# Attention over edges: gathers in a ring of five groups, larger attribute pieces, and another order of the work in a group

### What does this kernel compute?

```python
x_norm = _layernorm(x, ln_g, ln_b)
q = x_norm @ Wq.T + bq
k = x_norm @ Wk.T + bk
v = x_norm @ Wv.T + bv
dk = jax.nn.silu(edge_attr @ Wdk.T + bdk)
dv = jax.nn.silu(edge_attr @ Wdv.T + bdv)
attn = jnp.sum(q[dst] * k[src] * dk, axis=1)
attn = jax.nn.silu(attn) * _cosine_cutoff(edge_weight)
msg = v[src] * dv * attn[:, None]
agg = jax.ops.segment_sum(msg, dst, num_segments=x.shape[0])
out = agg @ Wo.T + bo
```

### What was edited?

- `kv` holds five groups instead of two, with one semaphore for each of them; a group's gather waits for the messages five groups back.
- TensorE picks q first in each group and multiplies the attributes second. VectorE adds before it marks, and makes the 0/1 picks after the weights; ScalarE copies the sums before it marks, and the four silus of a group stay together.
- The split goes by 2 pieces of 832 columns to a chunk: one buffer for the raw piece in place of two, and four stores at the end of the chunk's split (high and low together) in place of eight behind each pair of pieces.
- `total` is cleared in `attention_inputs` and not in `attention_edges`.

```diff
-SPLIT_COLS = 416
-SPLIT_PIECES = 32
+SPLIT_COLS = 832
+SPLIT_PIECES = 16
...
             def split_attr(c):
                 for r in range(2):
-                    for b in range(2):
-                        at = c * (4 * SPLIT_COLS) + (attr_split * SPLIT_PIECES + 2 * r + b) * SPLIT_COLS
-                        sp.dma_start(attr_raw[:, b, :], io["attr_t"][:, bass.ds(at, SPLIT_COLS)]).then_inc(attr_in[b], 16)
-                    for b in range(2):
-                        sp.wait_ge(attr_rest, c * 4 + 2 * r + b + 1)
...
-                        for part, (of, done) in enumerate(((attr_high, high_stored), (attr_low, low_stored))):
-                            for half in range(2):
-                                sp.dma_start(
-                                    io["attr_parts"][part * ATTR:(part + 1) * ATTR,
-                                                     bass.ds(at + half * (EDGES_P // 2), SPLIT_COLS)],
-                                    of[half * ATTR:(half + 1) * ATTR, b, :]).then_inc(done[b], 16)
+                    at = c * (2 * SPLIT_COLS) + (attr_split * SPLIT_PIECES + r) * SPLIT_COLS
+                    sp.dma_start(attr_raw[:, :], io["attr_t"][:, bass.ds(at, SPLIT_COLS)]).then_inc(attr_in, 16)
+                    sp.wait_ge(attr_rest, c * 2 + r + 1)
+                    sp.sem_inc(tick, 1)
+                for r in range(2):
+                    at = c * (2 * SPLIT_COLS) + (attr_split * SPLIT_PIECES + r) * SPLIT_COLS
+                    for half in range(2):
+                        sp.dma_start(
+                            io["attr_parts"].rearrange("(a f) e -> f a e", a=2)[
+                                :, :, bass.ds(at + half * (EDGES_P // 2), SPLIT_COLS)],
+                            attr_parts[half * ATTR:(half + 1) * ATTR, r, :, :]).then_inc(attr_stored[r], 16)
...
-            kv = sc.sb("kv", [P, U, 2 * D])
+            kv = sc.sb("kv", [P, RING * G, 2 * D])
...
                             nc.gpsimd.indirect_dma_start(
-                                kv[:, m % 2 * G + k, :], None, io["kv"],
+                                kv[:, step, :], None, io["kv"],
                                 bass.IndirectOffsetOnAxis(ap=src_now[:, turn, step:step + 1], axis=0),
-                                bounds_check=NODES_P - 1).then_inc(gathered[m % 2 * G + k], 16)
+                                bounds_check=NODES_P - 1).then_inc(gathered[first], 16)
...
 # TensorE, make(i, m, value): the loop over attr[...] into ps_d moves behind the loop over pick[...] into ps_q
...
                 def turn(g, m, value, more=True):
                     gate(g, m)
+                    copy_later(g, m - 1, value)
                     mark(g, m)
                     if more:
-                        activate(g, m + 1, range(0, 1))
-                    copy_later(g, m - 1, value)
-                    if more:
-                        activate(g, m + 1, range(1, G))
+                        activate(g, m + 1, range(G))
...
-                def turn(g, m, value, picks_on=True, more=True):
-                    pair(g, m)
+                def turn(i, m, value, picks_on=True, more=True):
+                    g = i * BODY
+                    pair(i, m)
                     score_steps(g, m)
-                    if picks_on:
-                        pick_places(g, m + 2)
+                    if value is not None:
+                        add(g, m - 1, value)
                     if more:
                         mark_spots(g, m + 1)
                     weigh(g, m)
-                    if value is not None:
-                        add(g, m - 1, value)
+                    if picks_on:
+                        pick_places(g, m + 2)
                     messages(g, m)
 
-                dve.sem_inc(messaged, 2)
+                dve.sem_inc(messaged, RING)
```

More of the change, by code:

```diff
@@ L717, in aggregate @@
         if attr_split is not None:
-            attr_raw = keep["tables"][:, 0:2 * SPLIT_COLS].rearrange("p (s e) -> p s e", s=2)
-            attr_high, attr_low = keep["attr_parts"][:, 0, :, :], keep["attr_parts"][:, 1, :, :]
-            attr_in, high_stored, low_stored = (sc.sems(n, 2) for n in ("attr_in", "high_stored", "low_stored"))
+            attr_raw, attr_parts = sc.sb("attr_raw", [P, SPLIT_COLS]), keep["attr_parts"]
+            attr_in, attr_stored = sc.sem("attr_in"), sc.sems("attr_stored", 2)
             attr_rounded, attr_rest = sc.sem("attr_rounded"), sc.sem("attr_rest")
@@ L759, in split_attr @@
                 for r in range(2):
-                    for b in range(2):
-                        at = c * (4 * SPLIT_COLS) + (attr_split * SPLIT_PIECES + 2 * r + b) * SPLIT_COLS
-                        sp.dma_start(attr_raw[:, b, :], io["attr_t"][:, bass.ds(at, SPLIT_COLS)]).then_inc(attr_in[b], 16)
-                    for b in range(2):
-                        sp.wait_ge(attr_rest, c * 4 + 2 * r + b + 1)
-                        sp.sem_inc(tick, 1)
-                        at = c * (4 * SPLIT_COLS) + (attr_split * SPLIT_PIECES + 2 * r + b) * SPLIT_COLS
-                        for part, (of, done) in enumerate(((attr_high, high_stored), (attr_low, low_stored))):
-                            for half in range(2):
-                                sp.dma_start(
-                                    io["attr_parts"][part * ATTR:(part + 1) * ATTR,
-                                                     bass.ds(at + half * (EDGES_P // 2), SPLIT_COLS)],
-                                    of[half * ATTR:(half + 1) * ATTR, b, :]).then_inc(done[b], 16)
+                    at = c * (2 * SPLIT_COLS) + (attr_split * SPLIT_PIECES + r) * SPLIT_COLS
[9 more added lines that the diff above has]
+                            attr_parts[half * ATTR:(half + 1) * ATTR, r, :, :]).then_inc(attr_stored[r], 16)
             def move_chunk(c):
@@ L810, in _ @@
             if attr_split is not None:
-                for b in range(2):
-                    sp.wait_ge(high_stored[b], 16 * SPLIT_PIECES + 1)
-                    sp.wait_ge(low_stored[b], 16 * SPLIT_PIECES + 1)
+                for r in range(2):
+                    sp.wait_ge(attr_stored[r], 16 * SPLIT_PIECES + 1)
         @block.vector
@@ L847, in _ @@
                         for r in range(2):
[L848 to L853, removed]
+                            dve.wait_ge(attr_rounded, j * 4 + par * 2 + r + 1)
+                            nc.vector.scalar_tensor_tensor(
+                                attr_parts[:, r, 1, :], attr_raw[:, :], keep["attr_scale"][:, 0:1],
+                                attr_parts[:, r, 0, :], ALU.mult, ALU.subtract).then_inc(attr_rest, 1)
                     dve.wait_ge(free, j * 2 + par + 1)
@@ L871, in _ @@
             if attr_split is not None:
-                for b in range(2):
-                    act.sem_inc(high_stored[b], 1)
-                    act.sem_inc(low_stored[b], 1)
+                for r in range(2):
+                    act.sem_inc(attr_stored[r], 1)
             with act.Fori(0, NODE_TILES // SLOTS) as i:
@@ L884, in _ @@
                         for r in range(2):
[L885 to L891, removed]
+                            act.wait_ge(attr_stored[r], j * 64 + par * 32 + 1)
+                            act.sem_inc(tick, 1)
+                            act.wait_ge(attr_in, j * 64 + (2 * par + r) * 16 + 16)
+                            act.sem_inc(tick, 1)
+                            nc.scalar.activation(attr_parts[:, r, 0, :], attr_raw[:, :], ACT.Identity,
+                                                 scale=keep["attr_scale"][:, 0:1]).then_inc(attr_rounded, 1)
                     act.wait_ge(free, j * 2 + par + 1)
@@ L1331, in attention_inputs @@
         loaded, stored = sc.sems("loaded", SLOTS), sc.sem("stored")
-        consts, normed, gained, shifted, turned, x_ready, multiplied, ready, tick = (
+        consts, normed, gained, shifted, turned, x_ready, multiplied, ready, tick, cleared = (
             sc.sem(n) for n in ("consts", "normed", "gained", "shifted", "turned", "x_ready", "multiplied", "ready",
-                                "tick"))
+                                "tick", "cleared"))
         block = sc.block()
@@ L1445, in _ @@
         def _(pool):
+            nc.gpsimd.memset(keep["total"][:, :, :], 0.0).then_inc(cleared, 1)
             finish_rounds(nc, pool, norm, [(io["kv"], lambda i: result[:, bass.ds(i * SLOTS, SLOTS), :])],
@@ L1466, in attention_edges @@
         same = outer.sb("same", [P, GROUPS])
-        total = outer.sb("total", [P, NODE_TILES + G - 1, D])
+        total = keep["total"]
         q_parts = outer.sb("q_parts", [P, NODE_TILES, 2, D], F16)
@@ L1481, in attention_edges @@
             w_scale = sc.sb("w_scale", [P, 2])
-            high_done, low_done, loaded, weights, cleared, own_sem = (
-                sc.sem(n) for n in ("high_done", "low_done", "loaded", "weights", "cleared", "own"))
+            high_done, low_done, loaded, weights, own_sem = (
```

(44 more changed lines are left out.)

### Where does the old version spend its time?

How to read it: one execution, slowest core, us unless ns; L and a number is a source line. 1 busy time by engine, 2 the same in 40 slices (tenths; PEclk the granted TensorE clock), 3 DMA queues, 4 the chain that set the end, 5 groups by cost and what they waited for, 6 DMA issues and landing times. The chain is left out here.

```text
span 2509.1 us, 46498 instructions
## 1 busy us (share of the span) xinstructions
PE 1823.4 (73%) x9499; PEld 1107.9 (44%) x9500; DVE 1334.4 (53%) x3236; ACT 841.7 (34%) x1595; POOL 569.6 (23%) x572
## 2 busy tenths in 40 slices
PE   4666666976973467859949388887888788855985
PEld 2444443544541333435525245444444454533543
DVE  8777664326111621014768567777777677745006
ACT  1255552001110021102311266666666666622000
POOL 1000000100000100000011365666666666610001
PEclk7666668988996787879979799999999999977997
DMA  2000005975334432232223366766666666665714
GB/s 78 4 0 0 0 0 156 301 222 154 88 94 115 136 91 71 82 107 86 84 76 115 107 185 182 190 187 184 187 183 184 181 186 187 180 221 183 233 44 145
DMA packets 289794, 326.78 MB, mean 130 GB/s; under 512 B 87465, under 2 KB 252219, under 8 KB 289725
## 3 DMA queue, kind: packets, MB, share of 16 engines
q1 hardware_dynamic: 245901, 174.24, 24.2%
q0 software_dynamic: 43840, 151.94, 20.3%
HBM read 251.69 MB, written 74.37 MB: 130 GB/s over the span
## 5 line engine op out<-in xcount | busy, mean ns | idle before, releaser
L1665 POOL DMA_INDIRECT edge_kv<-kv,edge_src_now x440 | 475.0, 1079 | 282.2 <-DVE edge_message L1840 153.5
L916 PE MATMUL agg_sums<-first_adj,agg_parts 128*128 x2400 | 439.1, 348 | 77.5 <-DVE agg_parts L835 58.5
L916 PEld LDWEIGHTS agg_sums<-first_adj,agg_parts 128*128 128x128 f16 x2400 | 241.9, 102 | 279.6 <-issue 123.6
L1743 ACT ACTIVATE edge_d_kv<-edge_ps_d,edges_d_scale 128x512 f32<-128x512 f32 x440 | 275.1, 681 | 4.0 <-PE edge_ps_d L1683 3.7
L1820 DVE TENSOR_TENSOR edge_prod<-edge_ps_q,edge_kv 128x512 f32<-128x512 f32 x220 | 150.8, 689 | 188.6 <-DMA edge_kv<-kv,edge_src_now 140.9
L1715 PE MATMUL edge_ps_m<-edge_message,edge_hot 128*128 128x256 f32 x880 | 239.3, 418 | 6.3
L641 ACT ACTIVATE first_adj<-build_part 128x1200 f32 x136 | 159.1, 1170 | 119.8 <-PE build_part L674 98.1
L1681 PE MATMUL edge_ps_d<-edges_w_high,edge_attr 128*128 128x512 f16 x440 | 172.1, 391 | 16.6 <-issue 10.5
L1715 PEld LDWEIGHTS edge_ps_m<-edge_message,edge_hot 128*128 128x128 f32 x880 | 160.6, 202 | 46.0 <-issue 7.4
L851 DVE SCALAR_TENSOR_TENSOR first_tables<-first_tables,all_attr_scale 128x416 f16<-128x416 f32 x64 | 39.0, 648 | 264.0 <-ACT first_tables L890 264.0
L1682 PE MATMUL edge_ps_d<-edges_w_low,edge_attr 128*128 128x512 f16 x440 | 171.4, 390 | 0.0
(11 more groups left out here) (316 smaller groups left out, 2443.9 us busy)
## 6 DMA issues: line engine op xcount, KB each, us to landing
adj_copy<-first_adj SPq DMA_DIRECT2D x8, 2500.0 KB, 14.0
second_adj<-adj_copy SPq DMA_DIRECT2D x6, 2500.0 KB, 10.1
edge_dst_all<-dst_place SPq DMA_DIRECT2D x110, 128.0 KB
edge_attr<-attr_parts SPq DMA_DIRECT2D x440, 32.0 KB
first_tables<-attr_t POOLq DMA_DIRECT2D x32, 416.0 KB, 5.1
first_tables<-attr_t SPq DMA_DIRECT2D x64, 208.0 KB, 2.5
attr_parts<-first_tables SPq DMA_DIRECT2D x256, 52.0 KB, 1.9
agg_t<-agg_staged SPq DMA_DIRECT2D x64, 200.0 KB, 1.9
```

The costliest lines, as they stand in the source:

```text
L916: last = nc.tensor.matmul(ps[:, par, h, 0:CHUNK], parts[:, s, part, h * P:(h + 1) * P], adj[:, s, bass.ds((j * 2 + par) * CHUNK, CHUNK)], ...
L1665: nc.gpsimd.indirect_dma_start(kv[:, m % 2 * G + k, :], None, io["kv"], bass.IndirectOffsetOnAxis(ap=src_now[:, turn, step:step + 1], axis=0),
L1743: nc.scalar.activation(d_kv[:, m % 2 * G + k, :], ps_d[:, k, :], ACT.Silu, scale=d_scale[:, 0:1]).then_inc(activated, 1)
```

### What were the times without the change?

| what | value |
|---|---|
| time, median of 3 runs | 2507.91 us (2503.16 to 2515.87) |
| the profiled execution: time, span | 2510.66 us, 2509.1 us |
| granted TensorE clock over the span | 0.856 |
| attention over edges, 1440 to 1800 us: busy of 360 us | PE 299.26, DVE 256.07, ACT 232.62, POOL 222.90 |
| the same stretch: granted clock, DMA share | 0.96, 0.68 |
| an aggregation with the split, 700 to 800 us: busy of 100 us | PE 54.31, DVE 11.91, ACT 11.33 |
| clearing `total` (POOL memset, one) | 6.07 us, from 1394.48 us |

### What did the forecast say?

It took VectorE's handshake to hold the attention, then ScalarE's chain (6.1 us per group), and SyncE's queue to pace the split stages. 2508 - 84 (attention) - 44 (split) = 2380; forecast 2385 us, between 2350 and 2430.

### Faster or slower?

New time over old: 0.9224, so faster.

The kernel after takes 2311.97 us (median; 2307.78 to 2323.32) against 2507.26 us before: ratio 0.9224, 95% interval 0.9183 to 0.9266, 195 us less. The forecast was 2385 us.

The account below looks back on a forecast made before the run.

Parts of the forecast that it names:

- the attention over edges: Attention over edges: a group falls from 7.06 to 6.3 us, 110 x 0.76 = 84 us saved.
- the split of the edge attributes: Two stages with the split: 2.5 and 3 us saved per chunk, 8 chunks each, 44 us.
- this mechanism: Attention: with five groups in the ring, VectorE's wait of 1.27 us per group for gathered rows should vanish.
- TensorE and GpSimd alone need 5.9 and 5.5 us a group: Attention: TensorE's busy time gives 5.9 us per group, and GpSimd alone needs about 5.5 us.
- ScalarE's chain from score to score takes 6.1 us, with jitter 6.3: Attention: ScalarE's chain from score to next score, estimated from durations, leaves 6.1 us; with some jitter a group takes 6.3.
- The split gives 2.5 us a chunk in the first stage, capped by TensorE's 19 to 20 us, and 3 us in the second, 44 us in all: Split stages, paced by SyncE's queue: fewer stores save some 8 us per chunk, other effects give back 4 to 5.
- TensorE's cap: First stage with the split: TensorE's own chunk of 19 to 20 us limits the gain.
- The memset was hidden: Clearing of total: the memset of 6 us was hidden and stays so, saving 0.
- Gathers running ahead stretch to 1.8 us each and make the kernel slower: Attention: gathers stretched to 1.8 us make GpSimd need 8.4 us per group, kernel about 2611 us; chance of slower 0.03.

### Why the kernel got faster by more than forecast

The forecast took 84 us off for the attention over edges and 44 us for the split of the edge attributes. Measured were 114 and 79 us, and 3 us between the two.

**The main cause is the ring.** Before, a group's gather could only be issued once the messages two groups back were made, and VectorE stood still 1.27 us a group until the rows came, in a group of 7.07 us. With five groups in `kv` as the only change the kernel took 2398.5 us instead of 2507.5, 109 of the 195 us, and that wait was gone. The forecast had this mechanism.

**The second cause is the split of the edge attributes in larger pieces**, 79 us in its own two stages. There SyncE's queue set the pace (22.7 and 28.1 us a chunk), and four stores of 3.0 us in all replaced two rounds of eight with 5.3 us each. With this change alone the kernel took 2444.6 us, 63 us less: 79.6 us less up to the attention, and 15.3 us more in it, where VectorE then stood still at the start of each pass.

**The order of the work is worth little without the ring and more with it.** Alone it took 5 us off (2502.3 us): VectorE's wait for q went, and its wait for gathered rows grew from 109 to 162 us in 600. On top of the ring it gives more. In the kernel as changed VectorE stands still 4 to 5 us at the start of each pass over ten groups. With 30 small instructions ahead of the loop, which move its code, that gap goes; the kernel took 2302.3 us instead of 2312.0 and its attention 667.6 us instead of 680.9. With the ring alone the attention takes 686.2 us. So the 114 us that it lost (794.5 to 680.9) are 108 for the ring and 18.6 for the order, less 13.3 for the gap, each from one trace. The gap is 36.3 us in 540; it costs so much less because the group at the start of a pass is late without it too.

Point by point:

- "TensorE and GpSimd alone need 5.9 and 5.5 us a group": neither sets the pace. Without a third of TensorE's attribute products (0.86 us a group) the kernel took 2306.5 us, within the spread of the 2312.0; with a quarter of the gathers gone as well, GpSimd waited 166 us of 540 and the kernel took 2309.1 us. The 5.5 us for GpSimd was too low besides: of a group's four pauses between gathers about one was hidden in the wait for messages, and the index copies were left out. Measured after the change, (404.6 + 102.6 + 15.9 + 4.2)/89.6 = 5.9 us, with the 4.2 us of index copies and 540/6.03 = 89.6 groups.
- "ScalarE's chain from score to score takes 6.1 us, with jitter 6.3": **this is the step that failed in the attention.** With TensorE and GpSimd ruled out, the chain is what is left, though no run shortened it; but it takes 5.54 and 5.68 us in turn. Durations added up overstate it, since instructions of one kind overlap: four silus of 681 ns mean take 2.40 us as a train, not 2.72, and four marks of 390 ns mean 1.26 us, not 1.56. The jitter was not what was forecast either: most groups repeat within 0.02 us. Instead one group in ten is 4 us late, which brings 5.6 to about 6.03. That is 1.04 us a group less than before, where 0.76 was forecast: 114 us against 84.
- "The split gives 2.5 us a chunk in the first stage, capped by TensorE's 19 to 20 us, and 3 us in the second, 44 us in all": **the other term that was mis-sized.** Measured, 79 us: 4.1 us a chunk on the average in the first stage and 5.4 in the second. In a chunk of the first that went from 22.7 to 18.3 us, the stores gave the 8 us forecast; the loads and passes took back 11.3 - 8.5 = 2.8 us, and a longer pause behind the stored results 0.6 us: 3.4 us, not 4 to 5. And TensorE's cap was not there. Before, it stood still 3.7 to 5.6 us ahead of each chunk, and its 100 products took 17.1 us at a granted clock of 1.00 and 18.5 at 0.92; afterwards it went through 456 products in 77.3 us without a pause, 17.0 us for 100, at a granted clock of 1.00 (651.7 to 726 us). Two rows of before and one of after:

```profile
700.31 17.09 PE L916 MATMUL agg_sums<-first_adj,agg_parts 128*128 x100 [3.73 <-DVE agg_staged L856]
723.02 18.45 PE L916 MATMUL agg_sums<-first_adj,agg_parts 128*128 x100 [5.62 <-DVE agg_staged L856]
...
659.71 77.30 PE L908 MATMUL agg_sums<-first_adj,agg_parts 128*128 x456
```

It was done at 737.0 us, ahead of the last chunk of SyncE's queue, which kept the pace at 18.3 to 18.8 us. In the second stage no cap was named, and the step from 3 or 4 to 3 us was caution only; the chunk went from 28.1 to 22.7 us.
- "The memset was hidden": nearly. From the next layer's first product to the first gather it is 279.2 to 280.3 us in the four traces with the memset of 6.07 us in its old place, and 276.9 to 277.2 in three with it moved. So moving it gave some 2 to 3 us.
- "Gathers running ahead stretch to 1.8 us each and make the kernel slower": a gather went from 1.08 to 1.12 us, at a DMA share of 0.78 instead of 0.67. That did not happen.

### What carries over to other kernels?

Take a buffer of two slots that one engine fills and another frees. It costs time as long as issuing and landing a transfer don't fit into the rest of a turn. More slots took away the whole wait here (109 us), while reordering alone only moved waits to another row and gave 5 us. Time a loop by the distance between two starts of the same instruction in the trace, not by a sum of mean durations, and look at more than ten turns: a rare long turn looks like jitter in the mean. Where a stage's queue is what ends last, count its issues. The times of the other engines in such a stage are those of engines that stood still, and no cap on the gain: TensorE's 100 products took 17.1 to 19.0 us with pauses between chunks and 17.0 without.

### What did the runs show of the hardware?

**Code that is loaded again in each pass of a loop.** VectorE's loop over ten groups stands still 4.0 to 5.1 us at the start of a pass in the kernel after. With the larger pieces of the split alone it is 2.6 to 3.8 us, though the attention loop is that of the kernel before, which has no such gap; only the code ahead of it had become shorter. Thirty instructions put in ahead of the loop of the kernel after took the gap away, and the packets of the instruction queue fell from 76 to 32.

The Trainium skill, on its page "Runtime: NRT & Kernel Launch", section "Instruction fetch mechanics", says that the code of most engines comes in blocks of 16 KiB (256 instructions), of which two are held, and that a taken branch to outside them has to wait for a fetch. The traces agree as far as they go: the gap stands at the branch back, it comes with 38 packets of the instruction queue from 1480 to 1960 us where the kernels without it have 1 or 2, and moving the code by 30 instructions takes it away.

**A pause of TensorE can cost more than itself.** In the kernel whose VectorE loop was moved, TensorE stood still 1.3 us at the start of six of nine passes. In three of them the granted clock was then at the lower level, 0.50 (1.2 GHz), for some 3.5 us, and the group took 9.3 us; in the other three it stayed at 1.00, and the group took 7.6 us. After pauses of 0.6 to 0.9 us, in the remaining three, it stayed at 1.00 too. In the kernel after, the late group falls on a lower clock (0.82 to 0.83 over the group) in four of eight passes.

**The cost of a store on its queue lay in its issue, not in its size.** Eight stores of 52 KB took 5.27 us on SyncE's queue, 0.66 us each, and four of 208 KB took 3.02 us, 0.76 us each.
